# Who issues the output stores: SyncE between its loads instead of ScalarE

### What is the reference?

```python
h = relu(layernorm(x))
S = (h @ W_l) @ (h @ W_r).T
x = x + adj @ h + gamma * (softmax(S) @ h @ W_h @ W_g)
h = relu(layernorm(x))
scale = sum(d_list * filt * d_list, axis=0)
x = x + adj @ (scale[:, None] * (adj @ (h @ weight))) + bias
```

### What does the change do?

The seven earlier blocks are stored by SyncE: the first five each behind the issue of a load (loads 41, 45, 49, 53 and 55), the next two behind the last loads. SyncE's stores wait for the same count. The last block is stored half by ScalarE (quarters 0 and 1) and half by SyncE (quarters 2 and 3). The number and size of the transfers stay.

```diff
@@ -52,6 +52,7 @@
             ENDS[v] = ("out", c)
     DONE = [(VU * v + VU, kind, c) for v, (kind, c) in sorted(ENDS.items())]
     done_at = {y: (m, kind, c) for m, (y, kind, c) in enumerate(DONE)}
+    LAST = DONE[-1][2]
     Y_BANK = {4: 0, 5: 1, 6: 5, 7: 2, 0: 3, 1: 4, 2: 3, 3: 4}
     OUT_BANK = {0: 0, 1: 1, 2: 5, 3: 2, 4: 3, 5: 4, 6: 3, 7: 4}
 
@@ -340,15 +341,30 @@
                     keep_xw(n // 16 - 2)
                 if n >= 32 and n % 16 == 0:
                     keep_rows(n // 16 - 2)
+            def store(i, qs):
+                c = DONE[8 + i][2]
+                sp.wait_ge(out_ready, i + 1)
+                for q in qs:
+                    dst = out.rearrange("(h q j k s) d -> h q k s j d", h=2, q=NQ, j=CT, k=4)[c // 4, q, c % 4]
+                    sp.dma_start(dst, outb[i % 2][SQ * q:SQ * (q + 1)]).then_inc(stored[i % 2], 16)
+
+
+            stores = {DONE[8 + i][0] // LU + 5: i for i in range(7)}
             for m in range(10, LOADS2):
                 load2(m)
+                if m in stores:
+                    store(stores[m], range(NQ))
                 if m == 24:
                     load_x1(0)
                     load_x1(1)
                 if m in (42, 46, 50, 54):
                     load_x1(2 + (m - 42) // 4)
-            for i in (6, 7):
-                load_x1(i)
+            for i in (4, 5, 6):
+                if i < 6:
+                    load_x1(2 + i)
+                if DONE[8 + i][0] // LU + 5 >= LOADS2:
+                    store(i, range(NQ))
+            store(7, (2, 3))
             for i in range(2):
                 sp.wait_ge(stored[i], 16 * NQ * BLOCKS // 2)
 
@@ -814,13 +830,12 @@
                                                     scale=scale[:, t:t + 1])
                     last.then_inc(z_hi_ok, 1)
 
-            def store(k):
-                _, kind, c = DONE[k]
-                if kind == "out":
-                    act.wait_ge(out_ready, k - 7)
-                    for q in range(NQ):
-                        dst = out.rearrange("(h q j k s) d -> h q k s j d", h=2, q=NQ, j=CT, k=4)[c // 4, q, c % 4]
-                        act.dma_start(dst, outb[k % 2][SQ * q:SQ * (q + 1)]).then_inc(stored[k % 2], 16)
+            def store_last():
+
+                act.wait_ge(out_ready, 8)
+                for q in (0, 1):
+                    dst = out.rearrange("(h q j k s) d -> h q k s j d", h=2, q=NQ, j=CT, k=4)[LAST // 4, q, LAST % 4]
+                    act.dma_start(dst, outb[1][SQ * q:SQ * (q + 1)]).then_inc(stored[1], 16)
 
             for n in range(-1, CYCLES + 4):
                 if n in first_done:
@@ -872,8 +887,8 @@
                         take2(done_at[y][0])
                     if y - 1 in done_at:
                         rows_high(done_at[y - 1][0])
-                    if y - 3 in done_at:
-                        store(done_at[y - 3][0])
+                    if y == TWO:
+                        store_last()
 
         @block.tensor
         def _(pe):
```

### What did one profiled run look like?

The page is one execution under the profiler, slowest core; times in us unless marked ns, Lnnn a source line. Parts: engine busy times, 40 slices in busy tenths (PEclk is TensorE's granted clock), DMA queues, the critical chain, the costliest instruction groups (busy, mean ns, idle before and its releaser), DMA issues.

```text
span 1099.7 us, 14578 instructions
## 1 busy us (share of the span) xinstructions
PE 1062.2 (97%) x5266; PEld 873.4 (79%) x5266; DVE 842.9 (77%) x1208; ACT 712.1 (65%) x905; POOL 331.3 (30%) x151
## 2 busy tenths in 40 slices
PE   4799999999999999999999999999999999999998
PEld 3588888888888787887888888887878888878876
DVE  5877787788777877878878787778886666588876
ACT  4755667557566666666666765857884555577774
POOL 1454444544544545444545445201000000000000
PEclk7899999999999999999999999999999999999999
DMA  9368878978978888789779779687998676699991
GB/s 206 97 184 224 217 193 213 246 192 210 249 201 214 236 209 227 215 208 235 209 204 239 219 199 325 217 357 312 414 358 314 245 273 230 240 341 391 393 360 39
DMA packets 120727, 270.93 MB, mean 246 GB/s; under 512 B 8016, under 2 KB 94800, under 8 KB 113232
## 3 DMA queue, kind: packets, MB, share of 16 engines
q1 hardware_dynamic: 115760, 267.77, 79.4%
q10 hardware_dynamic: 4896, 2.23, 0.7%
HBM read 195.00 MB, written 74.97 MB: 246 GB/s over the span
## 4 chain that ended last, share of the span: by engine, by line
PE 78%; DVE 10%; ACT 6%; issue 4%; ACTq 1%; POOL 0%; DMA 0%; DVEq 0%
PE bank L933 13%; PE bank L944 9%; PE bank L957 6%; PE bank L959 5%; PE bank L958 5%; PE bank L972 5%; PE bank L974 5%; PE bank L973 5%; PE bank L1039 4%; PE bank L1041 4%; PE bank L1040 4%; PE bank L1044 4%; PE bank L1046 3%; PE bank L1045 3%; DVE probT L519 2%
## 5 line engine op out<-in xcount | busy, mean ns | idle before, releaser
L366 POOL TENSOR_TENSOR asplit<-turned,asplit 128x1024 fp32r<-128x1024 f32 x128 | 306.3, 2393 | 330.3 <-ACT asplit L730 329.7
L734 ACT ACTIVATE probT<-bank 128x1024 fp32r<-128x1024 f32 x128 | 131.3, 1026 | 216.2 <-PE bank L944 216.2
L519 DVE TENSOR_TENSOR probT<-bank,probT 128x1024 fp32r<-128x1024 f32 x128 | 156.3, 1221 | 74.6 <-ACT probT L734 73.6
L933 PE MATMUL bank<-keys,qsplit 128*128 128x512 f32 x768 | 202.4, 400 | 6.3 <-DVE slots L495 4.9
L495 DVE TENSOR_SCALAR_CACHE_REDUCE slots<-bank 128x1024 f32<-128x1024 f32 x128 | 156.3, 1221 | 67.4 <-PE bank L933 65.2
L933 PEld LDWEIGHTS bank<-keys,qsplit 128*128 128x128 f32 x768 | 143.9, 191 | 37.4 <-issue 3.3
L515 DVE STREAM_TRANSPOSE turned<-adj_raw 128x1024 f32<-128x1024 f32 x128 | 159.0, 1242 | 2.1 <-DMA adjT<-turned 1.1
L730 ACT ACTIVATE asplit<-turned 128x1024 fp32r<-128x1024 f32 x128 | 134.4, 1050 | 29.4 <-PE bank L974 29.4
L743 ACT ACTIVATE slots<-slots,small 128x1024 f32<-128x1024 f32 x128 | 146.3, 1143 | 4.0 <-DVE small L502 4.0
L944 PEld LDWEIGHTS bank<-ident,slots 128*128 128x128 f32 x1024 | 120.1, 141 | 17.8 <-ACT slots L743 1.0
L944 PE MATMUL bank<-ident,slots 128*128 128x128 f32 x1024 | 133.2, 273 | 0.2 <-ACT slots L743 0.2
(11 more groups left out here) (156 smaller groups left out, 1785.7 us busy)
## 6 DMA issues: line engine op xcount, KB each, us to landing
adj_raw<-in_adj_dram SPq DMA_DIRECT2D x128, 512.0 KB, 8.5
adjT<-turned SPq DMA_DIRECT2D x128, 512.0 KB, 5.2
slots<-adjT SPq DMA_DIRECT2D x32, 2048.0 KB, 9.7
adj_raw<-adjT SPq DMA_DIRECT2D x24, 2048.0 KB, 9.4
xw_dram<-xw_new SPq DMA_DIRECT2D x14, 256.0 KB, 8.0
xb<-in_x_dram SPq DMA_DIRECT2D x32, 64.0 KB, 6.5
x_dram<-xb SPq DMA_DIRECT2D x8, 256.0 KB, 6.6
keys<-xw_dram SPq DMA_DIRECT2D x2, 1024.0 KB, 11.4
```

Source lines behind the costliest of these rows:

```text
L366: nc.gpsimd.tensor_tensor(a_lo[n % 2], turned[n % NT], a_hi[n % 2].bitcast(f32), ALU.subtract)\
L519: nc.vector.tensor_tensor(pT_lo, pT_ps[:, :], pT_hi.bitcast(f32), ALU.subtract).then_inc(pT_lo_ok, 1)
L933: last = mm(sco_ps[:, 512 * f:512 * (f + 1)], a, k[:, col:col + 512], start=s, stop=e)
```

### What were the times without the change?

| | |
|---|---|
| time, median of 3 runs | 1101.35 us (1101.22 to 1101.9) |
| profiled execution | 1101.46 us, span 1099.7 us |
| TensorE matmul busy | 1062.2 us (97%) |
| VectorE busy | 842.9 us (77%) |
| ScalarE busy | 712.1 us (65%) |
| GpSimd busy | 331.3 us (30%) |
| stores of the output, ScalarE | 32 issues, first at 980.8 us, last at 1097.4 us |

### Faster or slower?

Run time stayed within half a per cent, down by 0.47%.

| | before | after |
|---|---|---|
| time, median of 5 runs each | 1101.82 us (1101.22 to 1102.64) | 1096.4 us (1094.99 to 1097.84) |
| ratio | | 0.9953, 95% interval 0.994 to 0.9966 |
| profiled execution | 1101.46 us, span 1099.7 us | 1096.4 us, span 1094.6 us |
| TensorE matmul busy | 1062.2 us | 1061.0 us |
| ScalarE busy | 712.1 us | 714.3 us |

The kernel became faster by 0.47%, about 5.4 us by the medians.

What follows compares the result with a forecast made beforehand. TensorE was taken to set the pace in the last adjacency pass; 4.6 us of waits plus 0.9 us at the end gave 5.5 us, of which 5.2 were taken: 1096.1 us, 8 times in 10 between 1094.6 and 1098.4.

Steps and rivals of the forecast that it cites:

- The mechanism: Last adjacency pass: ScalarE's four issues per store (2.46 us) delay high and low parts, so TensorE runs dry.
- The size of the waits: TensorE's waits behind the seven intermediate stores should go nearly entirely: 3.3 + 0.2 + 7 x 0.16 = 4.6 us.
- The remainder: A small wait for the rows' transposes may remain, so 5.2 us was taken from the 5.5 us sum.
- The end: Last store, bare at the end: its 1.79 us of issuing, split over two engines, should take half, 0.9 us less.
- fit into its waiting: SyncE waited 241 us for free buffers in 38 waits, so some 2 us of issuing each time fits in between.
- the stores land later: Stores queue behind a 2 MB load on SyncE and land later, but their buffer is needed only two blocks on.
- The slower end that was feared: SyncE sends loads late, ScalarE waits some 1.5 us for each of five, ending at 1104 us; chance of slower 0.03.
- the two terms: The waits behind the seven stores (4.6 us) and the split last store (0.9 us), together 5.5 us.

### Why was the prediction right, and where a term was off?

The main cause of the gain of 5.4 us (1101.82 to 1096.4 us): ScalarE no longer spends 1.8 to 2.8 us on issuing each of seven stores, in the middle of preparing the buffers that TensorE multiplies next. A take here is ScalarE's read of an output block's sums out of PSUM, which marks the end of that block's multiplications; the time from the first of the eight takes to the last is called the stretch, and it holds the seven stores, one between each take and the next. With the seven stores moved to SyncE and nothing else, the stretch fell from 117.74 to 112.20 us, and the kernel took 1095.85 us against 1103.04 before.

**The mechanism.** The prediction said that a store lets TensorE run dry, since ScalarE's high part and then VectorE's low part come late. That held. TensorE's seven waits for the low part in `qsplit` (3.5 us by the trace) vanished entirely. It is the issuing and not the wait for the finished rows: with that wait kept in ScalarE's order and the issuing gone, the stretch stayed at 112.19 us. Nor is it the bytes: with ScalarE storing the same bytes in eight issues instead of four, the kernel took 1119.2 and 1123.5 us, against 1103.32 with four.

**The size of the waits, which missed.** The trace gives a matmul 0.39 us, though the next starts some 0.23 us later, so a wait counted from its end looks too short. The prediction added 0.16 us for this to each of the seven waits, 3.3 + 0.2 us by the trace, and came to 4.6 us. The stretch shrank by 5.57 us, so the trace's wait hid (5.57 - 3.5) / 7 = 0.30 us each time. The matmul starts behind the fifth store of the kernel before show where it lies:

```profile
1066.11 0.39 PE L1045 MATMUL bank<-probT,stat_hi 128*128 128x512 f32 x1
1066.34 0.39 PE L1046 MATMUL bank<-probT,stat_lo 128*128 128x512 f32 x1
1067.23 0.50 PE L1044 MATMUL bank<-qsplit,stat_hi 128*128 128x512 f32 x1 [0.50 <-DVE qsplit L603]
1067.57 0.40 PE L1045 MATMUL bank<-qsplit,stat_hi 128*128 128x512 f32 x1
```

It is 0.89 us from one start to the next where 0.23 is normal, and then 0.34 us once more, 0.77 us in all for a wait that the trace counts as 0.50. The second late start was left out of the sum. The better reading goes by the takes: before, each store made the time from one take to the next longer by its issuing time less 1.31 us (1.17 to 1.33 us over the seven), and this is ScalarE's lead. With two issues of each store left on ScalarE, the six that took 0.84 to 1.13 us made the time from take to take longer by 0.08 us at most, and the one that took 1.94 us by 0.67 us.

**The remainder.** The prediction took 5.2 us out of a sum of 5.5 for a wait that may remain behind the transposes of the rows. None remained: in the kernel after, TensorE's only wait from 970 us on is the one of 0.7 us for the take of the last block, which was there before.

**The end.** Half of the last store's issuing on SyncE was to save 0.9 us. It saved some 0.7 us, from 5.7 to 4.9 us (both rounded) from the last take to the end of the span, and 0.7 us where the split was made alone. Two issues side by side took 0.86 us instead of 1.79 for four, and the transfers issued last landed a little later after their issue (at most 2.0 us against 1.8). The execution times of the kernel with the split alone, 1102.72 against 1103.04 us, can't show so little.

**SyncE.** The stores were said to fit into its waiting. They do: with the seven blocks not stored at all the stretch took 112.19 us, with the stores on SyncE 112.17 us. In the kernel after, SyncE had finished issuing the fourth store at 1050.55 us and its next load left only at 1052.56 us, when a buffer had come free. The prediction had the stores land later; from the one output buffer (`hn`) they took 6.9 us in the median before and after, from the other (`oT`) 4.9 us from ScalarE and 6.0 us from SyncE, and nothing waited for it. The slower end that was feared, late loads, did not come; TensorE and ScalarE show no wait for a load there. The Trainium skill says in "DMA: Bandwidth & Descriptors", section "Issuing engines are not separate DMA queues", that issuing from another engine saves only the sequencer's time to initiate a transfer, usually small beside the transfer. The traces agree: in the kernel before a store's issue took 0.46 us in the median and its landing 6.9 us (`hn`). Here the landing was hidden, and the issue was the cost.

**The total.** That the forecast of 1096.1 us came so near to 1096.4 us is in part luck, as two misses cancel. The gain was forecast too small: the sum of the two terms is 6.3 us in the traces, not 5.5, of which 5.2 were taken. And the kernel before was taken as too fast: the forecast subtracts from 1101.35 us, the median of three runs, where 15 later runs had a median of 1103.04 us. Its profiled execution was an early one as well: it reached the first take at 976.27 us, and those of the change and of five experiments at 977.4 to 978.4 us. The kernels in which ScalarE no longer issued the seven stores, or only half of each, took 5.3 to 7.2 us less than the kernel before beside them, which fits the larger sum.

### What carries over to other kernels?

An engine that feeds the bottleneck through a ring can have a lead (1.3 us here), and what counts of anything put into its order is its length less that lead: look at the distance between two like marks (here the takes of the sums) with and without the insertion, and not at the bottleneck's counted idle time alone, which hid 2 of 5.6 us. Issues of transfers aren't busy time in the profile, so an engine at 65% can be the one that is late; move them to an engine that waits, behind a wait that ends at the same moment, and move only as many as exceed the lead if that engine is short of room.

### What did the runs show of the hardware?

Between 64 and 32 KB an issue took its time by the issue and not by its bytes. ScalarE's stores of 64 KB took 0.46 us each in the median (`hn`, the kernel before), and those of half the size, in the kernel with eight issues for a store, 0.45 us. The spread is wide: 0.32 to 1.05 us for a store's issue on ScalarE before, and up to 1.49 us on SyncE after. What lengthens an issue stays open.

The start of the kernel gives a scatter of 1 to 2 us that has nothing to do with its end. The same take of an attention block came at 95.27 us in the profiled execution of the kernel before, at 96.6 to 96.7 us in five others and at 97.70 us in one, and at the first take of an output block, 880 us later, these were still 1.2 to 1.4 us and 2.1 us behind. The granted clock between 30 and 60 us, a mean of full speed (2.4 GHz) and half of it (1.2 GHz), was 0.93 in the first, 0.89 in four and 0.83 in two of the others. One of these two was no later than those with 0.89, so the clock alone doesn't settle the lag; what does stays open.
